# A binarized depthwise convolution: one two-source comparison per pair of groups, flags of one and zero, means kept in PSUM

## The edit

The four comparisons of a step become one `tensor_tensor` over both groups, whose second source is the means, read from PSUM and broadcast. Its output is 1 or 0 instead of plus or minus a half. Twelve constant rows are added to the contraction (112 to 124 partitions): the flags hold -0.5 there, and the band matrices hold each tap once for each output row, so that the products take half of the tap sum off. ScalarE no longer copies means, its sums write their unused output back in place, and the averages alternate between two PSUM tensors. The batches of averages are cut a little differently, and set-up has more mask steps, a fill of the flags and three more loads of taps.

```diff
-BATCHES = ((0, 1), (1, 2), (2, 3), (3, 4), (4, 5), (5, 7), (7, 9), (9, 12), (12, 16))
+BATCHES = ((0, 1), (1, 2), (2, 3), (3, 4), (4, 5), (5, 6), (6, 8), (8, 10), (10, 13), (13, 16))
+ROWS = H + TAPS * WORD
...
-        bands = sb("bands", [H, HALF_GROUPS * GROUP_BYTES], FP8)
-        signs = sb("signs", [H, SIGN_BUFS, SIGN_BYTES], FP8)
+        bands = sb("bands", [ROWS, HALF_GROUPS * GROUP_BYTES], FP8)
+        flags = sb("flags", [ROWS, FLAG_BUFS, FLAG_BYTES], FP8)
...
+            for dh in range(TAPS):
+                rows = taps[H + dh * WORD:H + (dh + 1) * WORD, :, :]
+                src = kern_rows[dh:dh + 1, :].unsqueeze(0).to_broadcast([WORD, PERIOD, TC])
+                sp.dma_start(rows, src).then_inc(taps_loaded, 16)
...
+            nc.gpsimd.memset(flags[:, :, :], -0.5).then_inc(constants_ready, 1)
...
+            for k in range(TAPS + 1):
+                pool.wait_ge(mask_step, 6 + k)
+                nc.gpsimd.affine_select(out=in_place[QUARTER:, :], ...)
...
-            dve.wait_ge(mask_step, 3)
+            dve.wait_ge(mask_step, MASK_STEPS)
...
-                    nc.scalar.copy(means[:, these], averages[:, these]).then_inc(means_ready, 1)
...
-                    if after_first or n >= 2:
-                        act.wait_ge(sums_ready, i * SUMS + n - 1)
-                    nc.scalar.activation(unused, slots[0:H, slot_of(j, side), columns(side), ...],
+                    here = slots[0:H, slot_of(j, side), columns(side), g * GC:(g + 1) * GC]
+                    nc.scalar.activation(here, here,
                                          ACT.Copy, accum_out=sums[:, side, g:g + 1])
...
-                if b or after_first:
-                    pe.wait_ge(means_ready, i * len(BATCHES) + b)
+                if b >= 2:
+                    pe.wait_ge(flags_ready, i * STEPS + BATCHES[b - 2][1])
+                elif after_first:
+                    pe.wait_ge(flags_ready, i * STEPS)
...
-                    average = nc.tensor.matmul(averages[:, these],
+                    average = nc.tensor.matmul(averages[b % 2][:, these],
...
-                for k in range(PC // QC):
-                    g = q * PAIR + k // QUADS
-                    at = q * PC + k * QC
-                    compared = nc.vector.tensor_scalar(
-                        step_signs(s)[:, k, :, :], slots[0:H, slot_of(j, side), :, at:at + QC],
-                        means[:, g:g + 1], 0.5, ALU.is_ge, ALU.subtract, saturate=False)
-                compared.then_inc(signs_ready, 1)
+                    if first <= q < end:
+                        means = averages[b % 2][:, q * PAIR:(q + 1) * PAIR]
+                means = means.unsqueeze(1).unsqueeze(3).to_broadcast([H, SW + 1, PAIR, GC])
+                src = slots[0:H, slot_of(j, side), :, q * PC:(q + 1) * PC]
+                nc.vector.tensor_tensor(step_flags(s)[0:H].rearrange("p q w c -> p w q c"), src,
+                                        means, ALU.is_ge, saturate=False
+                                        ).then_inc(flags_ready, 1)
```

More of the change, by code:

```diff
@@ L34 @@
 LEAD = 2
-BATCHES = ((0, 1), (1, 2), (2, 3), (3, 4), (4, 5), (5, 7), (7, 9), (9, 12), (12, 16))
-SIGN_BUFS = 3
-SIGN_BYTES = PC * (SW + 1)
+BATCHES = ((0, 1), (1, 2), (2, 3), (3, 4), (4, 5), (5, 6), (6, 8), (8, 10), (10, 13), (13, 16))
+FLAG_BUFS = 3
+FLAG_BYTES = PC * (SW + 1)
 CONV_BUFS = 3
@@ L41 @@
 FULL = 128
+WORD = 4
+ROWS = H + TAPS * WORD
 GROUP_BYTES = MATS * H + FULL - H
 PERIOD = 8
+QUARTER = 96
+MASK_STEPS = 10
 ROUND = 3
@@ L64, in conv_preact @@
         slots = sb("slots", [FULL, SLOTS, SW + 1, C], F32)
-        bands = sb("bands", [H, HALF_GROUPS * GROUP_BYTES], FP8)
-        pattern = sb("pattern", [H, GROUPS, MATS, PERIOD], FP8)
-        signs = sb("signs", [H, SIGN_BUFS, SIGN_BYTES], FP8)
+        bands = sb("bands", [ROWS, HALF_GROUPS * GROUP_BYTES], FP8)
+        pattern = sb("pattern", [ROWS, GROUPS, MATS, PERIOD], FP8)
+        flags = sb("flags", [ROWS, FLAG_BUFS, FLAG_BYTES], FP8)
         sums = sb("sums", [H, SIDES, GROUPS], F32)
-        unread = sb("unread", [H, SW, GC], U8)
         averager = sb("averager", [H, 1], F32)
-        word_mask = sb("word_mask", [H, H // 4], I32)
+        word_mask = sb("word_mask", [ROWS, H // WORD], I32)
         conv = [ctx.enter_context(nc.psum_tensor(f"conv{i}", [FULL, GC * FULL], F32))
                 for i in range(CONV_BUFS)]
-        averages = ctx.enter_context(nc.psum_tensor("averages", [H, 512], F32))
-        unread_too = ctx.enter_context(nc.psum_tensor("unread_too", [H, 512], F32))
-        means = sums[:, 1, :]
+        averages = [ctx.enter_context(nc.psum_tensor(f"averages{k}", [H, 512], F32))
+                    for k in range(2)]
         left_loaded = [sem(f"left_loaded{j}") for j in range(ROUND)]
@@ L93, in conv_preact @@
         edges_saved = sem("edges_saved")
+        constants_ready = sem("constants_ready")
         sums_ready = sem("sums_ready")
         averages_ready = sem("averages_ready")
-        means_ready = sem("means_ready")
-        signs_ready = sem("signs_ready")
+        flags_ready = sem("flags_ready")
         conv_ready = sem("conv_ready")
@@ L102, in conv_preact @@
         taps = bands[:, 0:TAP_BYTES].bitcast(F32).rearrange("p (x j) -> p x j", x=PERIOD)
-        spare_bytes = 4 * (H + H // 4 + PERIOD)
+        spare_bytes = 4 * (H + H // WORD + PERIOD)
         spare = bands[:, TAP_BYTES:TAP_BYTES + spare_bytes].bitcast(F32)
         place_mask = bands[:, TAP_BYTES + spare_bytes:TAP_BYTES + spare_bytes + PERIOD].bitcast(U8)
-        in_band, in_word, in_place = (spare[:, 0:H], spare[:, H:H + H // 4],
-                                      spare[:, H + H // 4:])
+        in_band, in_word, in_place = (spare[0:H, 0:H], spare[:, H:H + H // WORD],
+                                      spare[:, H + H // WORD:])
         band_words = bands[:, :].bitcast(U32).rearrange("p (g n) -> p g n", g=HALF_GROUPS)
@@ L123, in step_of, with step_flags @@
             return side, (t + HALF_PAIRS * side) % PAIRS
-        def step_signs(s):
-            return signs[:, s % SIGN_BUFS, :].rearrange("p (q w c) -> p q w c", q=PC // QC, c=QC)
+        def step_flags(s):
+            return flags[:, s % FLAG_BUFS, :].rearrange("p (q w c) -> p q w c", q=PC // QC, c=QC)
         block = ctx.enter_context(nc.Block())
@@ L187, in _ @@
             nc.gpsimd.memset(averager[:, :], 1.0 / (H * W * GC)).then_inc(averager_ready, 1)
+            nc.gpsimd.memset(flags[:, :, :], -0.5).then_inc(constants_ready, 1)
             nc.gpsimd.memset(in_band, 255.0)
+            nc.gpsimd.memset(in_place, 0.0)
             nc.gpsimd.memset(in_word, 1.0).then_inc(mask_step, 1)
@@ L193, in _ @@
                                     fill=0.0, base=1, pattern=[[1, H]], channel_multiplier=-1)
-            nc.gpsimd.affine_select(out=in_word, in_=in_word, compare_op=ALU.is_ge,
-                                    fill=0.0, base=4, pattern=[[4, H // 4]],
+            nc.gpsimd.affine_select(out=in_word[0:H, :], in_=in_word[0:H, :],
+                                    compare_op=ALU.is_ge, fill=0.0, base=WORD,
+                                    pattern=[[WORD, H // WORD]],
                                     channel_multiplier=-1).then_inc(mask_step, 1)
@@ L199, in _ @@
                                     fill=0.0, base=1, pattern=[[-1, H]], channel_multiplier=1)
-            nc.gpsimd.affine_select(out=in_word, in_=in_word, compare_op=ALU.is_ge,
-                                    fill=0.0, base=1, pattern=[[-4, H // 4]],
+            nc.gpsimd.affine_select(out=in_word[0:H, :], in_=in_word[0:H, :],
+                                    compare_op=ALU.is_ge, fill=0.0, base=1,
+                                    pattern=[[-WORD, H // WORD]],
                                     channel_multiplier=1).then_inc(mask_step, 1)
             pool.wait_ge(mask_step, 3)
-            nc.gpsimd.tensor_copy(word_mask[:, :], in_word).then_inc(mask_step, 1)
-            pool.wait_ge(mask_step, 4)
+            last = ROWS - QUARTER - 1
+            nc.gpsimd.affine_select(out=in_word[QUARTER:, :], in_=in_word[QUARTER:, :],
+                                    compare_op=ALU.not_equal, fill=0.0,
+                                    base=-(H - QUARTER) * FULL, pattern=[[1, H // WORD]],
+                                    channel_multiplier=FULL).then_inc(mask_step, 1)
+            pool.wait_ge(mask_step, 4)
+            nc.gpsimd.affine_select(out=in_word[QUARTER:, :], in_=in_word[QUARTER:, :],
+                                    compare_op=ALU.not_equal, fill=0.0,
+                                    base=-last * FULL - (H // WORD - 1), pattern=[[1, H // WORD]],
+                                    channel_multiplier=FULL).then_inc(mask_step, 1)
+            pool.wait_ge(mask_step, 5)
+            nc.gpsimd.tensor_copy(word_mask[:, :], in_word).then_inc(mask_step, 1)
+            for k in range(TAPS + 1):
+                pool.wait_ge(mask_step, 6 + k)
```

(65 more changed lines are left out.)

## What the kernel has to compute

```python
def ste_sign(x):
    return jnp.where(x >= 0, 1, -1)

def _gn(v, G=32, eps=1e-5):                  # mean and variance over H, W and 8 channels
    g = v.reshape(B_, H_, W_, G, C_ // G)
    return ((g - mean(g)) / jnp.sqrt(var(g) + eps)).reshape(v.shape)

xq, kq = ste_sign(_gn(x)), ste_sign(kernel)  # kernel: 3 x 3 x 256 x 1
out = x + conv_general_dilated(xq, kq.reshape(3, 3, 1, 256), strides (1, 1), 'SAME',
                               feature_group_count=256)
```

## Where the time went without the edit

| | before |
|---|---|
| median of three runs | 1543.88 us (1542.31 to 1544.61) |
| profiled execution, time / span | 1545.42 us / 1543.7 us |
| VectorE busy | 1271.7 us, 82% of the span |
| TensorE matmul busy | 1046.0 us, 68% |
| GpSimd busy | 691.5 us, 45% |
| ScalarE busy | 615.0 us, 40% |
| packets of the main DMA queue | 76.5% of 16 engines' span |
| chain that ended last | DMA 39%, VectorE 25%, TensorE 20%, issue 10%, ScalarE 3% |

### Profiler output for the unedited kernel

One profiled execution on the slowest core, in us unless ns is written; L12 is line 12 of the kernel. 1 busy time (PEld: TensorE's weight loads), 2 busy tenths in 40 slices (PEclk: granted clock), 3 DMA queues, 4 the chain that ended last, 5 costly groups with the idle time before them and its releaser, 6 DMA issues.

```text
span 1543.7 us, 60029 instructions
## 1 busy us (share of the span) xinstructions
PE 1046.0 (68%) x25152; PEld 1008.6 (65%) x25152; DVE 1271.7 (82%) x2569; ACT 615.0 (40%) x2225; POOL 691.5 (45%) x541
## 2 busy tenths in 40 slices
PE   0666857667587776758676586777767767776763
PEld 0666757667576766758676586666767666666662
DVE  3596988969799796988979699797978969789694
ACT  2751705436162542705345161543615345251400
POOL 4751545535245552535554244553525554235550
PEclk9996776868777676876869677686877867678586
DMA  8649598695968959598795959969597895969544
GB/s 311 288 150 376 217 364 333 250 364 193 373 261 335 378 196 356 214 365 316 275 376 204 362 223 364 354 220 373 210 355 282 308 388 181 361 179 312 191 165 171
DMA packets 70137, 443.69 MB, mean 287 GB/s; under 512 B 8332, under 2 KB 8332, under 8 KB 69852
## 3 DMA queue, kind: packets, MB, share of 16 engines
q1 hardware_dynamic: 69852, 439.63, 76.5%
HBM read 234.08 MB, written 205.52 MB: 285 GB/s over the span
## 4 chain that ended last, share of the span: by engine, by line
DMA 39%; DVE 25%; PE 20%; issue 10%; ACT 3%; SPq 2%; DVEq 0%; ACTq 0%
DMA out_dram<-slots 29%; DVE signs L386 15%; PE conv L308 14%; DMA slots<-x_dram 10%; DVE slots L396 9%; PE averages L296 6%; ACT unread L249 1%; SPq L140 1%; ACT unread_too L249 1%; SPq L171 1%; SPq L145 0%; ACT sums L239 0%; DVE bands L349 0%; DVEq L393 0%; DVEq L54 0%
## 5 line engine op out<-in xcount | busy, mean ns | idle before, releaser
L308 PE MATMUL conv<-signs,bands 112*128 112x56 fp8e4 (+1 forms) x24576 | 962.6, 206 | 284.3 <-DVE signs L386 177.3
L308 PEld LDWEIGHTS conv<-signs,bands 112*128 112x128 fp8e4 x24576 | 931.6, 109 | 317.5 <-issue 314.3
L217 POOL TENSOR_TENSOR bands<-pattern,word_mask 112x672 int32<-112x672 int32 x528 | 687.3, 1333 | 813.1 <-PE conv L308 790.7
L386 DVE TENSOR_SCALAR signs<-slots,sums 112x228 fp8e4<-112x228 f32 x2048 | 784.4, 456 | 213.1 <-ACT sums L239 212.7
L396 DVE TENSOR_TENSOR slots<-slots,conv 112x896 f32<-112x896 f32 x512 | 558.9, 1094 | 25.1 <-PE conv L308 25.1
L249 ACT ACTIVATE unread_too<-slots 112x448 f32<-112x448 f32 x512 | 272.4, 532 | 408.9 <-DMA slots<-x_dram 397.9
L249 ACT ACTIVATE unread<-slots 112x448 uint8<-112x448 f32 x512 | 286.9, 560 | 0.0
L296 PE MATMUL averages<-sums,averager 112*112 112x2 f32 (+3 forms) x576 | 117.3, 307 | 190.3 <-ACT unread L249 161.1
L296 PEld LDWEIGHTS averages<-sums,averager 112*112 112x112 f32 x576 | 108.5, 270 | 194.4 <-issue 192.9
L239 ACT COPY sums<-averages 112x2 f32<-112x2 f32 (+1 forms) x144 | 23.3, 162 | 262.2 <-PE averages L296 262.2
L249 ACT ACTIVATION_READ_ACCUMULATOR unread_too<-slots 112x1 f32 x512 | 95.7, 187 | 0.0
(11 more groups left out here) (13 smaller groups left out, 2.0 us busy)
## 6 DMA issues: line engine op xcount, KB each, us to landing
slots<-x_dram SPq DMA_DIRECT2D x240, 896.0 KB, 10.7
out_dram<-slots SPq DMA_DIRECT2D x256, 784.0 KB, 10.9
slots<-x_dram SPq DMA_DIRECT2D x16, 784.0 KB, 11.7
bands<-kern_dram SPq DMA_DIRECT2D x6, 126.0 KB
bands<-kern_dram SPq DMA_DIRECT2D x2, 84.0 KB
bands<-kern_dram SPq DMA_DIRECT2D x2, 42.0 KB
```

Source lines behind the costliest of these rows:

```text
L217: nc.gpsimd.tensor_tensor(dst, src, msk, ALU.mult).then_inc(bands_ready, 1)
L308: product = nc.tensor.matmul(sums_to[:, lo:hi], bands[:, at:at + FULL], moving[:, lo + off:hi + off], start=dw == 1, stop=dw == 2)
L386: compared = nc.vector.tensor_scalar(step_signs(s)[:, k, :, :], slots[0:H, slot_of(j, side), :, at:at + QC], means[:, g:g + 1], 0.5, ALU.i ...
```

## On the chip

New time over old: 0.950, so faster.

| | before | after |
|---|---|---|
| median | 1543.1 us (4 runs, 1538.69 to 1544.61) | 1465.49 us (4 runs, 1458.88 to 1467.86) |
| ratio to before, 95% interval | | 0.950 (0.9466 to 0.9534) |
| profiled execution, time / span | 1545.42 / 1543.7 us | 1458.88 / 1456.9 us |
| VectorE busy | 1271.7 us, 82% | 1064.6 us, 73% |
| TensorE matmul busy | 1046.0 us, 68% | 950.5 us, 65% |

The change is faster by 77.6 us, 5.0%. Both profiled executions lie within 0.5% of their medians, but that of after is the fastest of its four, so differences between the two traces come out a little larger (86.8 us of span) than between the medians.

What follows compares the result with a forecast made beforehand. VectorE was taken to bound each image's left half. Savings of 64 us over sixteen images plus 5 us in the last right half, less about 3 us set-up, made 66 us; forecast 1475 us, likely 1435 to 1520.

Steps and rivals of the forecast that it cites:

- The bound: Left half of each image: VectorE limits it while DMA engines idle, 50.5 us from first sums to first store.
- The new step: VectorE in the left half: one comparison of 1.05 us replaces four taking 1.43 us; step about 2.05 us, from 2.43.
- The saving per image: Left half: 3.3 us from eleven steps plus about 0.7 us for the removed ScalarE hop; 4 us an image, 64 us over sixteen.
- last eleven steps: Left-half steps after the first five or so: each saves 0.3 us, together 3.3 us an image.
- first five steps: Start of the left half: these stay bound by TensorE at clock 0.50, about 3.1 us per 48 matmuls.
- The last image: Right half of the last image: it gives another 5 us.
- Set-up: Start of the run: mask steps, a fill of the flags and three more tap loads take back about 3 us.
- sum of 66 us: Whole kernel: 64 us over sixteen images plus 5 us in the last right half, less about 3 us set-up.
- The feared loss: New comparison costs 1.6 us instead of 1.05, step grows 0.2 us, time about 1585 us; chance of slower 0.11.

## Afterwards

### Why the prediction was nearly right

The main cause of the gain is the shorter VectorE step in the left half of each image, at the end of which the DMA engines stand idle (share 0.03) until the half can be stored: with the four comparisons put back alone the kernel took 1532.68 us where it had taken 1465.49, so 67 of the 78 us hang on the one comparison. With four comparisons the changed kernel was still 8.7 us faster than the kernel before beside it (1541.34 us), although its longer set-up costs about 10 us; so the other parts of the change are worth about 19 us together, an estimate that takes the parts as independent.

*The bound.* The prediction said that VectorE bounds the left half of an image, that this half lies between the arrival of an image and the first store, and that the right half is hidden behind transfers. The traces agree: the left half fell from 51.5 to 46.1 us in the mean, and the transfers behind it hardly changed (41.1 and 40.9 us).

*The new step.* The prediction took 1.05 us for the comparison and 2.05 us for the step, from the addition, which has the same form. The chain shows 2.02 us, where it was 2.43. The comparison's own record is 1097 ns, and it hardly varies: 1093 to 1106 over 512 of them. If a comparison costs a fixed part and a part by element, four at 1.43 us and one at 2.02 - 1.0 = 1.02 us over the same 912 elements give about 0.14 us for the fixed part, three of which were saved; that is an estimate, as the two forms also differ in their sources. The Trainium skill, "VectorE: DVE Perf Modes", section "The TRN2 errata", bears on both: operations with a source in SBUF pay a fixed cost per instruction, so that many small ones cost more than a large one, and an fp32 `tensor_tensor` addition over N elements takes (N + 151) / 0.96 ns, measured there for 512 and 2048 elements. For 912 elements that makes an estimate of 1107 ns; the trace has 1097 for the comparison, within 1%.

*The saving per image.* The prediction forecast 4 us an image, 64 us in all: 3.3 us from the last eleven steps of the left half, and 0.7 us for the copy of the means by ScalarE, nothing else being saved in the first five steps, which it left to TensorE. The two profiled executions differ by 5.3 us in the left half. The eleven steps gave 3.3 us, as forecast (27.8 to 24.5 us); the first five, from the first sums to the end of the fifth addition, gave about 2 us (23.7 to 21.6), and this term was too small. The one comparison accounts for 3.8 of the 5.3 us (with four put back the left half took 50.0 us instead of 46.1). The other 1.5 us come from other parts of the change, and 1.3 of them lie in the first five steps, which took 22.4 us with four comparisons put back. The copy of the means explains only a part: with it put back alone the kernel took 1470.41 us, 4.9 us more, or 0.3 us an image, which is not clear of the noise.

*The last image.* It was to give 5 us in its right half beside the 4 us of its left half. From its first sums to the end the traces differ by 12.6 us: 4.2 in the right half, near the forecast, and 8.4 in the left.

*Set-up: the step that failed.* The prediction let the longer set-up cost "about 3 us", and the runs showed about 10: without the three extra tap loads alone the kernel took 1455.64 us, 9.9 us less. It named these loads beside the mask steps, which end before 10 us, but did not ask where they stand in the queue: ahead of all but the first piece of the first image, so that the whole image waits behind them. The two misses, the cost of set-up too small and the saving per image too small, worked against each other. That the forecast of 1475 us is only 9.5 us off is partly luck; its sum of 66 us, taken from the 1543.88 us of the kernel before, would have given 1478.

*The feared loss.* A comparison that scatters fp8 bytes and broadcasts means was to cost 1.6 us at the worst. It did not. But its price does depend on where the means lie, which the prediction did not ask. With one two-source comparison alone in the kernel before, the means being read from SBUF, the kernel took 1507.38 us, only 34 us below the kernel before beside it (1541.34): comparisons averaged 1281 ns and ran up to 2289, and GpSimd's band builds, 1333 ns each before, took 1966. With the means in PSUM (and the other parts of the change, but without the extra loads) it is 1455.64 us, another 52 us. How much of these is the place of the means is not shown. In the profiled executions the kernel with the means in SBUF is behind the changed one by 2.5 us in a left half, and 1.9 of these lie in the first five steps, where it takes 23.5 us, as the kernel before did; only about 0.6 lie in the other eleven. The Trainium skill, "SBUF — State Buffer", section "Who interferes with whom", says that a VectorE operation with two SBUF inputs contends with a GpSimd operation that reads SBUF, and one with at most one SBUF input, outside the two-port modes, does not. The traces agree on both: builds of 1966 ns in the first case and 1338 ns with the means in PSUM.

*The clock.* The mean granted clock of TensorE rose from 0.761 to 0.835, and a reader could take that for the cause. It is not the main one: the changed kernel with four comparisons had 0.81 to 0.82 and still took 1532.68 us. The values of the flags alone do not raise it either: the kernel with one comparison and means in SBUF also makes ones and zeros, and had 0.77 to 0.78. The rise is there where the unexplained time is: in the first five steps of a left half the clock was 0.52 in the mean in the kernel before, also with the one comparison alone, and 0.63 in the changed kernel, 0.64 with four comparisons put back. Which part of the change raised the clock, and whether the rise is the cause of the unexplained part of the 1.5 us an image, was not tried and stays open.

### What to carry to other kernels

Find the stretch in which the transfers wait for an engine, and count that engine's instructions there: merging four short operations into one was worth 0.4 us a step, and it counted only there and in the last right half of the run, which no transfers hide. Ask of every two-source operation where its second source lies and who else reads SBUF meanwhile: with the small operand in SBUF instead of PSUM the comparison took 1281 ns instead of 1097 and GpSimd's builds 1966 instead of 1338, though what that alone costs the kernel was not measured. And ask what stands ahead of the first data in the queue: three set-up loads of 96 KB each cost this kernel 9.9 us.

### What the runs showed of the hardware that was not expected

Three loads of 96 KB each, one row of taps repeated eight times in each of four partitions, held up what stood behind them by 11 to 12 us. The mean busy share of the 16 DMA engines read 1.09 meanwhile, yet they moved 121 GB/s from 17 to 21 us where they moved 425 without these loads, at a share of 1.02. So a DMA share near 1 does not by itself mean that data moves at the full rate; the GB/s beside it has to be read too.
